# Shared zero rows and columns between the padded patches of layer 3, and taps over the patches' rows alone

**Trace summary.** How to read it: one execution, slowest core, us unless ns; L and a number is a source line. 1 busy time by engine, 2 the same in 40 slices (tenths; PEclk the granted TensorE clock), 3 DMA queues, 4 the chain that set the end, 5 groups by cost and what they waited for, 6 DMA issues and landing times. The chain is left out here.

```text
span 30601.5 us, 155505 instructions
## 1 busy us (share of the span) xinstructions
PE 21580.9 (71%) x40992; PEld 5586.5 (18%) x40992; DVE 22758.1 (74%) x11912; ACT 14270.9 (47%) x17217; POOL 20768.1 (68%) x5013
## 2 busy tenths in 40 slices
PE   7778477784777847778477784777847778477784
PEld 1121111211112111121111211112111121111211
DVE  8849688496884968849688496884968849688496
ACT  5535255352553525535255352553525535255352
POOL 7939379393793937939379393793937939379393
PEclk8879689796887968879688796887968879688796
DMA  4525345253452534525345253452534525345253
GB/s 116 126 49 138 75 116 126 49 138 75 116 126 49 138 75 116 126 49 138 75 116 126 49 139 75 116 125 48 138 75 116 126 49 138 75 116 126 49 139 75
DMA packets 1063979, 3083.26 MB, mean 101 GB/s; under 512 B 326904, under 2 KB 345496, under 8 KB 1053872
## 3 DMA queue, kind: packets, MB, share of 16 engines
q1 hardware_dynamic: 1063088, 3073.31, 43.0%
HBM read 1280.32 MB, written 165.22 MB: 47 GB/s over the span
## 5 line engine op out<-in xcount | busy, mean ns | idle before, releaser
L725 DVE TENSOR_TENSOR_SCAN arena<-ps,arena 128x1024 f32<-128x1024 f32 x6144 | 13932.6, 2317 | 572.3 <-ACT ps L651 233.9
L565 PE MATMUL ps<-arena,scan_consts 128*32 128x512 f32 x24576 | 11894.2, 646 | 3053.9 <-POOL arena L762 3051.4
L762 POOL TENSOR_TENSOR arena<-arena 128x2048 f32<-128x2048 f32 x3072 | 13824.2, 4529 | 0.0
L651 ACT ACTIVATE ps<-arena 128x1024 f32<-128x1024 f32 x6144 | 6797.5, 1108 | 5481.9 <-DVE arena L725 5468.6
L708 DVE TENSOR_TENSOR arena<-ps,arena 128x2048 f32<-128x2048 f32 x2048 | 4678.7, 2285 | 1249.0 <-ACT ps L636 1238.3
L565 PEld LDWEIGHTS ps<-arena,scan_consts 128*32 128x32 f32 x24576 | 2601.6, 117 | 12667.5 <-issue 7550.1
L754 POOL TENSOR_TENSOR arena<-arena 128x2048 f32<-128x2048 f32 x1024 | 4638.2, 4529 | 315.3 <-DMA arena<-arena 253.4
L549 PE MATMUL ps<-xs,arena 96*128 96x512 f32 (+1 forms) x4096 | 2816.8, 838 | 320.3 <-DVE arena L708 287.9
L742 POOL TENSOR_TENSOR arena<-arena,xs 96x1024 f32<-96x1024 f32 x512 | 1338.5, 2616 | 2087.6 <-ACT arena L621 2087.6
L1029 POOL TENSOR_TENSOR arena<-arena 96x1024 f32<-96x1024 f32 x192 | 445.6, 2340 | 3081.8 <-DVE arena L1120 3081.8
L636 ACT ACTIVATE ps<-arena 128x1024 f32<-128x1024 f32 x2048 | 2081.1, 1016 | 449.8 <-DMA arena<-arena 393.8
(11 more groups left out here) (116 smaller groups left out, 12584.8 us busy)
## 6 DMA issues: line engine op xcount, KB each, us to landing
arena<-arena SPq DMA_DIRECT2D x3072, 512.0 KB, 9.0
arena<-rows_scratch SPq DMA_DIRECT2D x2048, 512.0 KB, 5.1
rows_scratch<-arena SPq DMA_DIRECT2D x256, 128.0 KB, 6.3
gate_scratch<-arena SPq DMA_DIRECT2D x64, 384.0 KB, 3.4
arena<-gate_scratch SPq DMA_DIRECT2D x64, 384.0 KB, 5.5
xs<-x_in SPq DMA_DIRECT2D x8, 3072.0 KB, 23.5
out<-arena SPq DMA_DIRECT2D x64, 384.0 KB, 3.0
fold_scratch<-arena SPq DMA_DIRECT2D x8, 2916.0 KB, 16.6
```

The costliest lines, as they stand in the source:

```text
L565: mm = pe.matmul(ps[32 * q:32 * q + 32, YBANK + half, :], state_sum, ring[:, P % RING, u, half * T:(half + 1) * T], start=False, stop=r == ...
L651: act.activation(decay_bank(U), dt_rep[:, dt_slot[g], :], ACT.Exp, scale=neg_a[:, col:col + 1])\
L725: v.tensor_tensor_scan(state, flip(decay_bank(U), k), state, 0.0 if first else carry[:, p, u:u + 1], ALU.mult, ALU.add).then_inc(S.h_made, 1)
L762: pool.tensor_tensor(ring[:, P % RING], ring[:, P % RING], c_rep[:, 2 * n:2 * n + 2, :], ALU.mult)\
```

**Starting point.**

| what | before |
|---|---|
| median of 3 runs | 30617.96 us |
| profiled execution, its own time | 30603.25 us |
| its span, first to last instruction | 30601.5 us |
| VectorE (DVE) busy | 22758.1 us, 74% |
| GpSimd (POOL) busy | 20768.1 us, 68% |
| TensorE (PE) busy | 21580.9 us, 71% |
| ScalarE (ACT) busy | 14270.9 us, 47% |
| taps of L1360 on VectorE, all images | 1131.5 us in 192 operations |
| mean granted TensorE clock | 0.828 |

**Computes.**

```python
CB = 64; WINDOWS = [4, 8, 12]
for nw in WINDOWS:
    s = H // nw
    k = s + H % nw
    hi = (jnp.arange(nw) * s)[:, None] + jnp.arange(k)[None, :]
    patches = xc[:, :, hi][..., hi]
    u3 = patches.transpose(0, 1, 3, 5, 2, 4).reshape(N, C * k * k, nw * nw)
    u4 = u3.reshape(-1, C, k, k)
    a = _se(_conv1x1(u4, w2, b2), wse1, wse2) + _dwconv3x3(u4, wpos, bpos)
    ...
    out_list.append(folded / cnt[None, None, :, :])
out = _conv1x1(jnp.concatenate(out_list, axis=1) + x, w3, b3)
```

**Change tried.** The padded copy of a patch has k + 1 rows and columns in place of k + 2: the zero column at the left of a row also ends the row before it, and the zero row above a patch also lies below the patch before it. 2 KP + 2 elements are added behind the last patch for the last rows and columns that are read. The result of the taps has k rows of k + 1 elements for each patch, without the padding rows, so a tap is an operation over P2 runs of k (k + 1) elements, with a step of (k + 1)(k + 1) in its source; before, it was one run over the whole padded copy. The elements of a tap go from 2554 to 2176, from 3178 to 2304 and from 8688 to 6480.

```diff
-    KP = k + 2
-    LU, LP = P2 * kk, P2 * KP * KP
+    KP = k + 1
+    LU, LP = P2 * kk, P2 * KP * KP + 2 * KP + 2
...
-    acc = cv.take(128, LP)
+    acc = cv.take(128, P2 * k * KP)
...
-    pad4 = pad.rearrange("p (n y x) -> p n y x", n=P2, y=KP)
-    acc4 = acc.rearrange("p (n y x) -> p n y x", n=P2, y=KP)
+    pad4 = pad[:, 0:P2 * KP * KP].rearrange("p (n y x) -> p n y x", n=P2, y=KP)
+    acc4 = acc.rearrange("p (n y x) -> p n y x", n=P2, y=k)
...
-                lo, n = KP + 1, LP - 2 * KP - 2
+                dst = acc.rearrange("p (n r) -> p n r", n=P2)
                 for j in range(9):
-                    off = lo + (j // 3 - 1) * KP + j % 3 - 1
-                    src, dst, tap = pad[:, off:off + n], acc[:, lo:lo + n], w["dw"][:, j:j + 1]
+                    off = j // 3 * KP + j % 3
+                    src, tap = pad[:, off:off + P2 * KP * KP].rearrange("p (n r) -> p n r", n=P2)[:, :, 0:k * KP], w["dw"][:, j:j + 1]
...
-                v.tensor_tensor(uc4, uc4, acc4[:, :, 1:k + 1, 1:k + 1], ALU.add).then_inc(S.joined, 1)
+                v.tensor_tensor(uc4, uc4, acc4[:, :, :, 0:k], ALU.add).then_inc(S.joined, 1)
```

**Estimate beforehand.** VectorE was taken to set the time, with layers one behind the other; 28.8 us from eight accumulating taps and 1.8 us from the first make 30.6 us an image, 245 in eight: 30618 - 245 = 30373 us, between 30350 and 30400.

**Effect.** The kernel now needs 0.81% less time.

| | before | after |
|---|---|---|
| median of 4 runs | 30612.79 us (30605.32 to 30619.18) | 30364.58 us (30358.86 to 30376.31) |
| span of the profiled execution | 30601.5 us | 30374.5 us |
| VectorE busy | 22758.1 us | 22510.7 us |
| GpSimd busy | 20768.1 us | 20722.9 us |

The ratio is 0.9919, with a 95% interval of 0.9904 to 0.9934: 248 us less between the medians. The profiled execution of after is the longest of its four and that of before is shorter than all of its own, so the spans of the two profiles are only 227 us apart.

The account below looks back on a forecast made before the run.

Parts of the forecast that it names:

- the shorter taps on VectorE: Nine taps a set, every operation and transfer kept: 378, 874 and 2208 fewer elements a tap, 30.6 us an image saved.
- VectorE sets the end of the stretch: Third set before the change: GpSimd's product is over at 3664.9, the last three taps at 3683.3; only then the sum.
- the forecast had 30.6: Saving in us an image over the three sets' taps, 245 us in eight images.
- the first six taps of the third set as waiting for nothing: Third set on VectorE: taps run back to back; the first six and the column sums before them wait for nothing.
- The price of an element: Eight accumulating taps on VectorE: 6.39 us for 6134 elements, 1.04 ns each, saving 28.8 us an image.
- 0.51 ns an element and 1.8 us: First tap on VectorE: 320 ns for 624 elements, 0.51 ns each, saving 1.8 us an image.
- Gaps in a tap's source: Taps' reads of the padded copy: gaps between runs cost nothing, as in layer 0's taps, 1024 elements in 1274 ns.
- Its strongest way to a slower kernel: VectorE's taps: 40 ns for each of 1008 run starts, 40 us an image against 30.6 saved, 30695 us; slower 0.02.
- The loss beside GpSimd's product: Third set's last three taps lose 9.5 us beside the product; that stays, and at 30.5 us they still outlast it.
- the width of its range: 30350 to 30400 us for the kernel, wide for how the product and shorter taps share their time.

**Why the prediction was right.**

It named the shorter taps on VectorE as the whole effect, and that is the cause of the measured outcome: the accumulating taps take 231.0 us less over the execution and the first taps 14.4 us less, 245.4 us together, while the kernel takes 248 us less (30612.79 to 30364.58 us). The difference of 2.6 us between the two is less than executions of one kernel differ by (17 us after the change).

**VectorE sets the end of the stretch.** That held after the change too. In the third set the product on GpSimd ends 13.8 us before the last tap does (3632.5 and 3646.3), and the final addition follows the tap at once. Time taken off the taps came off the stretches one for one: from the copy of the patches to the end of the final addition, the three sets of the first image take 179.7 us before (33.6, 39.3 and 106.7) and 149.0 us after (30.3, 31.5 and 87.2), 30.7 us less, where the forecast had 30.6. VectorE waits for the patches as long as before, 547.6 and 546.7 us in all. The forecast read the first six taps of the third set as waiting for nothing; its first tap does wait 1.2 us for GpSimd's copy into the padded copy, in both kernels, so this changes nothing in the sum.

**The price of an element.** The forecast took 1.04 ns an element from five-tap groups of three sizes. That gave 28.8 us an image for eight taps; measured are 231.0 / 8 = 28.9 us. For the first tap it took 0.51 ns an element and 1.8 us; measured are 14.4 / 8 = 1.8 us. The undisturbed taps show the same price and a fixed part beside it: 2176 elements take at least 2.47 us and 6480 take 6.96 us, so 4304 elements make 4.49 us, 1.04 ns each, and 0.2 us of a tap does not depend on its size. VectorE: DVE Perf Modes, a page of the Trainium skill, states a clock of 0.96 GHz in its section "Specifications". In its section "Mode 1× (REGULAR) — the baseline", the mode that it gives for `tensor_tensor` in fp32, it states one result a cycle. An estimate from these two is 1.04 ns an element. The taps, which are scalar_tensor_tensor operations with two sources, agree with their 1.04 ns.

**The two halves of the change.** With the padded copy shared but the taps run flat over all of it, the kernel took 30443.10 us, 174 us less than before, with 164.3 us less in the taps' rows. The taps over the patches' rows alone bring the rest, 79 us between the medians and 81.1 us in the taps' rows of the profile. The smaller copy is cleared faster (7.36 to 6.12 us in the third set), but GpSimd clears it while the patches are on their way: in the first image after the change the clearing ran from 3544.49 to 3550.61 and the patches arrived at 3565.44.

**Gaps in a tap's source.** The forecast held them free, on the strength of an operation of another layer that reads rows of 64 elements and takes 1274 ns for 1024. Its strongest way to a slower kernel was a price of 40 ns for the start of each of the 1008 runs of an image. With the same number of elements in one single run, the third set's tap took 8163 ns in the mean; with 72 runs 8164 ns; with 720 runs of 9 elements 8163 ns. Spread over 648 further runs, a difference of 1 ns is 0.002 ns a run, in place of the 40 ns. The kernels took 30367.67, 30364.58 and 30364.47 us. In all of them only the read of the padded copy has gaps; the result that a tap adds to and writes lies in one piece.

**The loss beside GpSimd's product.** The forecast kept 9.5 us of it as a constant and gave it as the reason for the width of its range. It did stay. In the third set the last three taps took 30.53 us where three undisturbed ones of 6.96 us take 20.88 us, a loss of 9.65 us; before, it was 37.43 us and three of 9.26, a loss of 9.65 us too. The two smaller sets, of which the forecast said nothing, also lose, 3.2 us each before and after, so they drop out of the difference. With the product cut to one patch of each partition the loss was gone (20.97 us) and the kernel took 30250.19 us. So the loss belongs to the product, whose size the change leaves alone, and it can't shrink with the taps. What was not foreseen is that the product itself got shorter, 17.17 to 14.86 us: it waits for the tap that runs when it begins, and that tap is 2.30 us shorter. Nothing depends on that, as the product ended before the taps did in both kernels.

**What to carry to other kernels.**

Where VectorE works through padded data in a chain of multiply-and-add operations, the time is the elements walked, zeros included. Cut the rows that only carry padding and share the zeros between neighbours. Breaking the source into short runs cost nothing here, down to runs of 8 fp32 elements; shorter runs, 2-byte types and a result with gaps were not tried. The loss beside GpSimd's product is to be added as a fixed amount that goes by the size of the product (9.65 us for 5832 elements, 3.2 us for 2048), and not as a share of the operations that it slows.

**What the runs showed of the hardware.**

VectorE and GpSimd took turns here; neither worked at half speed. These are single accumulating taps (L1360) in the third set of the first image: the tap during which the product begins and the tap behind it. Their durations stand in ns as least, median and most, so the first number is the former tap and the last number the latter. First before the change, then after it:

```profile
L1360 DVE SCALAR_TENSOR_TENSOR arena<-arena x2: 9259/14047/18835, 3645.8 to 3655.1; 128x8688 f32<-128x8688 f32 x2
```

```profile
L1360 DVE SCALAR_TENSOR_TENSOR arena<-arena x2: 6959/11747/16535, 3615.8 to 3622.8; 128x6480 f32<-128x6480 f32 x2
```

The tap during which the product begins is not slowed (9.26 and 6.96 us); the next one is longer by 18.84 - 9.26 = 9.58 and 16.54 - 6.96 = 9.58 us. The product, reported from 3647.73 to 3664.90 before the change and from 3617.66 to 3632.52 after it, went on for 9.8 us after the end of that first tap in both (taps' ends at 3655.1 and 3622.8). So its 17.17 and 14.86 us are a wait for the running tap and 9.8 us of its own work, during which VectorE stands. The means over all eight images, before the change, with the zeros shared but the taps flat (7200 elements), and after it, bear this out:

```profile
L1306 POOL TENSOR_TENSOR arena<-arena 128x5832 f32<-128x5832 f32 x8 | 137.3, 17165 | 472.1 <-ACT arena L1336 472.1
```

```profile
L1306 POOL TENSOR_TENSOR arena<-arena 128x5832 f32<-128x5832 f32 x8 | 124.9, 15614 | 403.9 <-ACT arena L1336 403.9
```

```profile
L1306 POOL TENSOR_TENSOR arena<-arena 128x5832 f32<-128x5832 f32 x8 | 118.9, 14865 | 370.9 <-ACT arena L1336 370.9
```

An undisturbed tap takes 9259, 7708 and 6959 ns in these three kernels. From one to the next the same product gets shorter by 1551 and 749 ns, and the tap by 1551 and 749 ns. The reported duration of an operation on GpSimd can be wait for the most part: with 81 elements in place of 5832 it still showed 5.24 us, of which some 5.1 us passed before the running tap ended.

The Trainium skill, SBUF — State Buffer, section "SBUF: two separate sides", says that the port pair shared by VectorE and GpSimd is "an **exclusive lock**, not a bandwidth split", which a VectorE operation with two inputs in SBUF contends for with a GpSimd operation that reads SBUF. The runs agree, down to the one that came later waiting: the product for the running tap, then the next tap for the product.

The first tap of the third set may show the same against a clearing. After the change it starts 0.2 us after GpSimd began to clear the output image (3.50 us) and takes 6.69 us for 6480 elements, where 2304 elements take 1.48 us undisturbed; at 0.51 ns for each of the 4176 further ones that would be 3.6 us. The 3.1 us left over are about as long as the rest of that clearing (3.3 us), and before the change, with 8688 elements and 3178 undisturbed ones (7.84 and 1.94 us), 3.1 us are left over as well. Moving the clearing out of the way was not tried, so that the clearing is the cause is not shown.
